# Recommender attention: sums picked on GpSimd, scores from one history per matmul

### What does this kernel compute?

```python
Q = target_item @ W_q                                   # 2048 x 128
K = jnp.einsum('bld,da->bla', history_sequence, W_k)
V = jnp.einsum('bld,da->bla', history_sequence, W_v)
scores = jnp.einsum('ba,bla->bl', Q, K) / SCALE         # 2048 x 200
scores = scores * mask[:, 0, :].astype(scores.dtype)
attention = jax.nn.relu(scores)
out = jnp.einsum('bl,bla->ba', attention, V)
out = out @ W_o + target_item
```

### What does the change do?

A score matmul now streams one history of 200 columns past a stationary that holds that row's g alone and zeros elsewhere; twice as many matmuls add into the same 200 columns of PSUM, and each row ends with its own scores. The selector on the mask and the maximum are gone: VectorE multiplies the scores with the mask once, and the relu moves to the copies in which ScalarE places the weights. The picking of each row's own sums leaves TensorE for GpSimd: one multiplication of the 640 columns of sums with a per-row pick, and four additions that fold ten groups into one; TensorE then transposes the result in one matmul (`turn_picked`), and `product` comes in the middle of the following window. The last window still uses `turn_sums`. The clear of `g_cols` at the start covers twice the columns, the result is added into `tgt_t` in place, and one PSUM bank serves all products.

```diff
-C_ID, C_OWN, C_SEL, C_END = 0, 128, 160, 162
+C_ID, C_OWN, C_PICK, C_END = 0, 128, 160, 170
...
-        g_cols = sb("g_cols", [P, 2, TILES, STEPS, 2, COLS])
+        g_cols = sb("g_cols", [P, 2, TILES, STEPS * PAIRS, COLS])
         tgt_t = sb("tgt_t", [P, B // 2])
-        outs = sb("outs", [P, B // 2])
         const = sb("const", [P, C_END])
         msk = sb("msk", [P, WINDOWS, L], I32)
-        msk_own = sb("msk_own", [P, 2, L])
-        masked = sb("masked", [P, 2, L])
+        msk_f = sb("msk_f", [P, L])
...
+        picked = sb("picked", [P, 2 * SQ])
...
-        ps_out = [bank("ps_out0"), bank("ps_out1")]
+        ps_out, ps_m = bank("ps_out"), bank("ps_m")
...
+            nc.gpsimd.memset(picked[:], 0.0).then_inc(picked_done, 1)
+            def pick_sums(w):
+                pool.wait_ge(sums_read, 2 * w + 2)
+                keep = const[:, C_PICK:C_PICK + 10].rearrange("p (k o) -> p k o", o=1).broadcast_to([P, 10, 2 * SQ])
+                flat = sums[:].rearrange("p k u c -> p k (u c)")
+                nc.gpsimd.tensor_tensor(flat, flat, keep, ALU.mult).then_inc(own_done, 1)
+                pool.wait_ge(own_done, w + 1)
+                flat = sums[:].rearrange("p k u c -> p (k u c)")
+                n = 2 * SQ
+                nc.gpsimd.tensor_tensor(flat[:, 0:5 * n], flat[:, 0:5 * n], flat[:, 5 * n:10 * n], ALU.add).then_inc(halved, 1)
+                pool.wait_ge(halved, w + 1)
+                nc.gpsimd.tensor_tensor(flat[:, 0:2 * n], flat[:, 0:2 * n], flat[:, 2 * n:4 * n], ALU.add).then_inc(quartered, 1)
+                pool.wait_ge(quartered, w + 1)
+                nc.gpsimd.tensor_tensor(flat[:, 0:n], flat[:, 0:n], flat[:, n:2 * n], ALU.add).then_inc(paired, 1)
+                pool.wait_ge(paired, w + 1)
+                pool.wait_ge(csum_done, w + 1)
+                nc.gpsimd.tensor_tensor(picked[:], flat[:, 0:n], flat[:, 4 * n:5 * n], ALU.add).then_inc(picked_done, 1)
+            pool.wait_ge(const_loaded, 16)
+            pick_sums(0)
+            with pool.Fori(1, WINDOWS - 1) as w:
+                pick_sums(w)
...
-                    flat = g_cols[rows, p].rearrange("p t s q c -> p t (s q c)")
+                    flat = g_cols[rows, p].rearrange("p t n c -> p t (n c)")
                     dst = bass.AP(flat.tensor, flat.offset + par * (COLS // 2),
-                                  [flat.ap[0], [STEPS * 2 * COLS, TILES], [COLS + 2, STEPS * 2], [1, 2]])
-                    last = nc.scalar.copy(dst, src.rearrange("p t (n i) -> p t n i", i=2))
+                                  [flat.ap[0], [STEPS * PAIRS * COLS, TILES], [COLS + 1, STEPS * PAIRS]])
+                    last = nc.scalar.copy(dst, src)
...
-                ge(act, masked_done, w)
+                ge(act, att_made, w)
                 src = (msk[:, w] if isinstance(w, int) else msk[:, bass.ds(w, 1)].rearrange("p o l -> p (o l)"))
-                for i in range(2):
-                    last = nc.scalar.activation(msk_own[:, i, :], src, ACT.Copy, scale=const[:, C_SEL + i:C_SEL + i + 1])
-                last.then_inc(msk_placed, 1)
+                nc.scalar.copy(msk_f[:], src).then_inc(msk_placed, 1)
...
-                    last = nc.scalar.copy(w_all[rows, :, :, :, g].rearrange("p j t u r -> p (j t u) r"),
-                                          ps_at[rows, 0:(JS + 1) * D].rearrange("p (n r) -> p n r", r=8))
+                    last = nc.scalar.activation(w_all[rows, :, :, :, g].rearrange("p j t u r -> p (j t u) r"),
+                                                ps_at[rows, 0:(JS + 1) * D].rearrange("p (n r) -> p n r", r=8), ACT.Relu)
...
-                ge(act, csum_done, w)
+                ge(act, picked_done, w + 1)
                 nc.scalar.copy(sums[:, :, u, :], ps_c[u][:, 0:SU].rearrange("p (k c) -> p k c", c=SQ)).then_inc(sums_read, 1)
...
-                act.wait_ge(csum_done, w + 1)
-                ge(act, product_done, w)
+                act.wait_ge(csum_done, w + 2)
+                ge(act, product_done, w + 1)
                 nc.scalar.copy(csum_t[:], ps_turn[0:2 * SQ, 0:P]).then_inc(csum_read, 1)
             def window(w, p, pair):
                 place_weights(w - 1)
+                read_csum(w - 2)
                 if not isinstance(w, int) or w < WINDOWS - 1:
                     place_g(w + 1, 1 - p)
                 place_mask(w, pair)
                 read_sums(w - 1, 0)
                 read_sums(w - 1, 1)
-                read_csum(w - 1)
...
-                nc.vector.tensor_tensor(masked[:].rearrange("p i l -> p (i l)"), ps[:, 0:2 * L],
-                                        msk_own[:].rearrange("p i l -> p (i l)"), ALU.mult).then_inc(masked_done, 1)
-                dve.wait_ge(masked_done, w + 1)
                 ge(dve, at_done, w)
-                nc.vector.tensor_tensor(att[:], masked[:, 0, :], masked[:, 1, :], ALU.max).then_inc(att_made, 1)
+                nc.vector.tensor_tensor(att[:], ps[:, 0:L], msk_f[:], ALU.mult).then_inc(att_made, 1)
                 dve.wait_ge(att_made, w + 1)
...
-            def add_target(w, p):
-                dve.wait_ge(product_done, w + 1)
+            def add_target(w):
+                dve.wait_ge(product_done, w + 2)
                 at = slice(w * HALF, (w + 1) * HALF) if isinstance(w, int) else bass.ds(w * HALF, HALF)
-                nc.vector.tensor_tensor(outs[:, at], ps_out[p][:, 0:HALF], tgt_t[:, at], ALU.add).then_inc(out_ready, 1)
+                nc.vector.tensor_tensor(tgt_t[:, at], ps_out[:, 0:HALF], tgt_t[:, at], ALU.add).then_inc(out_ready, 1)
...
-                for q in range(2):
+                for r in range(PAIRS):
                     for t in range(TILES):
-                        op = nc.tensor.matmul(ps[t * COLS:(t + 1) * COLS, 0:2 * L], g_cols[:, p, t, s, q, :],
-                                              hist[:, s, t, 2 * q:2 * q + 2].rearrange("p i l -> p (i l)"),
-                                              start=(s == first and q == 0), stop=(s == end and q == 1),
+                        op = nc.tensor.matmul(ps[t * COLS:(t + 1) * COLS, 0:L], g_cols[:, p, t, s * PAIRS + r, :], hist[:, s, t, r],
+                                              start=(s == first and r == 0), stop=(s == end and r == PAIRS - 1),
                                               tile_position=(0, t * COLS))
...
+            def turn_picked(w):
+                pe.wait_ge(picked_done, w + 2)
+                nc.tensor.matmul(ps_turn[0:2 * SQ, 0:P], picked[:], ident, start=True, stop=True).then_inc(csum_done, 1)
...
-            def product(w, p):
-                pe.wait_ge(csum_read, w + 1)
+            def product(w, last=False):
+                pe.wait_ge(csum_read, w + 2)
+                if last:
+                    pe.wait_ge(out_ready, w)
                 for h in range(2):
-                    op = nc.tensor.matmul(ps_out[p][:, 0:HALF], m_out[:, h].rearrange("c u o -> c (u o)"),
+                    op = nc.tensor.matmul(ps_out[:, 0:HALF], m_out[:, h].rearrange("c u o -> c (u o)"),
                                           csum_t[:].rearrange("c (m h r) -> c m h r", h=2, r=8)[:, :, h, :],
...
                 score(w, p, 0)
                 turn_weights(w - 1)
+                turn_picked(w - 2)
                 score(w, p, 1)
                 sum_first(w - 1, 1 - p, 0)
                 sum_second(w - 1, 1 - p, 0)
+                product(w - 2)
                 score(w, p, 2)
                 sum_first(w - 1, 1 - p, 1)
                 sum_second(w - 1, 1 - p, 1)
                 score(w, p, 3)
-                turn_sums(w - 1)
-                product(w - 1, 1 - p)
...
             turn_last_weights(1)
             sum_first(last, 1, 0, WINDOWS)
             sum_second(last, 1, 0)
-            turn_sums(last - 1)
+            turn_picked(last - 1)
             sum_first(last, 1, 1, WINDOWS + 1)
             sum_second(last, 1, 1)
-            product(last - 1, 0)
+            product(last - 1, True)
             turn_sums(last)
-            product(last, 1)
+            product(last, True)
...
-    c[p, C_SEL + p % 2] = 1
+    c[p, C_PICK + p % 8] = 1
+    c[p, C_PICK + 8 + p % 8 // PAIRS] = 1
```

More of the change, by code:

```diff
@@ L82, in attention_kernel @@
         scored = sem("scored")
-        msk_placed, masked_done = sem("msk_placed"), sem("masked_done")
+        msk_placed = sem("msk_placed")
         att_made, att_ready = sem("att_made"), sem("att_ready")
@@ L87, in attention_kernel @@
         ctx_done, sums_read = sem("ctx_done"), sem("sums_read")
+        own_done, halved, quartered, paired, picked_done = (sem(n) for n in (
+            "own_done", "halved", "quartered", "paired", "picked_done"))
         csum_done, csum_read = sem("csum_done"), sem("csum_read")
@@ L143, in _ @@
             sp.wait_ge(out_ready, WINDOWS - 1)
-            sp.dma_start(out[:, 0:B // 2 - HALF], outs[:, 0:B // 2 - HALF]).then_inc(out_stored, 16)
+            sp.dma_start(out[:, 0:B // 2 - HALF], tgt_t[:, 0:B // 2 - HALF]).then_inc(out_stored, 16)
```

(32 more changed lines are left out.)

### What did one profiled run look like?

The page is one execution under the profiler, slowest core; times in us unless marked ns, Lnnn a source line. Parts: engine busy times, 40 slices in busy tenths (PEclk is TensorE's granted clock), DMA queues, the critical chain, the costliest instruction groups (busy, mean ns, idle before and its releaser), DMA issues.

```text
span 273.9 us, 9502 instructions
## 1 busy us (share of the span) xinstructions
PE 234.2 (85%) x4176; PEld 134.5 (49%) x4176; DVE 245.1 (89%) x198; ACT 77.1 (28%) x190; POOL 3.8 (1%) x7
## 2 busy tenths in 40 slices
PE   2478797989989897998989898998979799898986
PEld 1113354564545554564545555465545555454564
DVE  0589899999999999999999999999999999999940
ACT  4013504114141512315141321415151231514231
POOL 5000000000000000000000000000000000000000
PEclk9999999999999999999999999999999999999999
DMA  7999999999999999999999999999999999999202
GB/s 246 426 436 421 425 429 423 417 425 425 425 424 430 419 428 422 428 423 430 424 424 428 428 424 422 426 431 425 421 426 436 419 422 426 421 437 422 115 2 77
DMA packets 11387, 107.92 MB, mean 394 GB/s; under 512 B 1392, under 2 KB 2800, under 8 KB 3312
## 3 DMA queue, kind: packets, MB, share of 16 engines
q1 hardware_dynamic: 11088, 107.22, 93.1%
q10 hardware_dynamic: 288, 0.54, 0.5%
HBM read 107.23 MB, written 0.52 MB: 393 GB/s over the span
## 4 chain that ended last, share of the span: by engine, by line
DMA 45%; DVE 22%; issue 20%; PE 10%; SPq 1%; DVEq 0%; ACT 0%
DMA hist<-history 45%; DVE turned L263 16%; PE ps_c L363 6%; DVE turned_rest L272 2%; PE ps_score L353 2%; DVE masked L285 1%; DVE att L291 1%; PE ps_turn L415 1%; SPq L103 1%; PE ps_out L425 0%; DVE outs L301 0%; SPq L116 0%; PE ps_c L378 0%; DVE turned L268 0%; PE ps_at L403 0%
## 5 line engine op out<-in xcount | busy, mean ns | idle before, releaser
L263 DVE STREAM_TRANSPOSE turned<-hist 128x3072 f32<-128x3072 f32 x62 | 208.4, 3362 | 9.6 <-DMA hist<-history 5.5
L353 PE MATMUL ps_score<-hist,g_cols 128*32 128x400 f32 x1024 | 103.9, 520 | 27.6 <-DMA hist<-history 27.4
L363 PE MATMUL ps_c<-turned,w_all 128*32 128x256 f32 x1536 | 89.1, 379 | 0.0
L363 PEld LDWEIGHTS ps_c<-turned,w_all 128*32 128x32 f32 x1536 | 50.5, 110 | 39.0 <-issue 11.9
L353 PEld LDWEIGHTS ps_score<-hist,g_cols 128*32 128x32 f32 x1024 | 30.0, 111 | 64.1 <-DMA hist<-history 31.3
L182 ACT COPY w_all<-ps_at 32x448 f32<-32x448 f32 x60 | 31.4, 524 | 47.6 <-PE ps_at L390 47.1
L198 ACT COPY sums<-ps_c 128x320 f32<-128x320 f32 x32 | 13.6, 426 | 89.4 <-PE ps_c L378 89.4
L415 PEld LDWEIGHTS ps_turn<-const,sums 128*64 128x64 f32 x256 | 16.1, 138 | 9.3 <-issue 9.1
L415 PE MATMUL ps_turn<-const,sums 128*64 128x16 f32 x256 | 17.7, 210 | 0.0
L272 DVE STREAM_TRANSPOSE turned_rest<-hist 128x128 f32<-128x128 f32 x64 | 17.3, 270 | 0.0
L390 PEld LDWEIGHTS ps_at<-const,att 128*32 128x32 f32 x720 | 14.1, 110 | 4.5 <-issue 3.5
(11 more groups left out here) (41 smaller groups left out, 54.3 us busy)
## 6 DMA issues: line engine op xcount, KB each, us to landing
hist<-history SPq DMA_DIRECT2D x63, 1600.0 KB, 11.5
hist<-history SPq DMA_DIRECT2D x2, 800.0 KB, 6.9
msk<-mask SPq DMA_DIRECT2D x8, 200.0 KB, 10.6
out<-outs SPq DMA_DIRECT2D x1, 480.0 KB, 2.5
tgt_t<-target_t ACTq DMA_DIRECT2D x1, 448.0 KB, 3.9
w_s<-weights SPq DMA_DIRECT2D x1, 128.0 KB, 2.4
const<-consts ACTq DMA_DIRECT2D x1, 81.0 KB, 2.6
tgt_t<-target_t SPq DMA_DIRECT2D x1, 64.0 KB, 3.7
```

Source lines behind the costliest of these rows:

```text
L263: nc.vector.transpose(turned[:, p * STEPS + s].rearrange("p n j c -> p n (j c)"), hist[:, s].rearrange("p t r l -> p (t r) l")[:, :, 0:MAI ...
L353: op = nc.tensor.matmul(ps[t * COLS:(t + 1) * COLS, 0:2 * L], g_cols[:, p, t, s, q, :], hist[:, s, t, 2 * q:2 * q + 2].rearrange("p i l -> ...
L363: nc.tensor.matmul(ps_c[u][t * COLS:(t + 1) * COLS, 0:CU], w_all[:, j, t, u].rearrange("p g r -> p (g r)"), turned[:, slots, t * PAIRS:(t ...
```

### What were the times without the change?

| | us |
|---|---|
| median of 3 runs (lowest to highest) | 276.3 (275.83 to 276.3) |
| the profiled execution, its own time | 275.73 |
| the profiled execution, its span in the trace | 273.9 |
| TensorE matmul (PE) busy | 234.2 (85%) |
| TensorE weight load (PEld) busy, overlaps PE | 134.5 (49%) |
| VectorE (DVE) busy | 245.1 (89%) |
| ScalarE (ACT) busy | 77.1 (28%) |
| GpSimd (POOL) busy | 3.8 (1%) |
| DMA, 107.92 MB, mean over the span | 394 GB/s |

### What was expected?

The history's loads, at DMA share 1.01 and 426 GB/s, were taken to pace the steady part, counted as 0. Tail terms 0.5 + 1.0 - 0.3, about 1.2 us, gave 275.1 us, 8 times in 10 between 273.6 and 277.2.

### Faster or slower?

Run time stayed within half a per cent, down by 0.44%.

| | us | ratio to the kernel before (95% interval) |
|---|---|---|
| before, median of 7 runs | 276.13 (275.76 to 276.98) | |
| after, median of 7 runs | 274.98 (274.43 to 275.61) | 0.9956 (0.9942 to 0.997) |
| the profiled execution after, its own time | 274.98, span 273.2 | |

The change makes the kernel 1.15 us faster by these medians. Busy times on the page after: PE 221.8 us, PEld 151.3, VectorE 239.7, ScalarE 71.3, GpSimd 53.8.

A forecast was written before the change was run, and what follows sets the result against it.

The forecast's parts named there:

- the sum's 1.2 us: Tail: 0.5 us from VectorE plus 1.0 from TensorE's picking less 0.3 of waiting, about 1.2 us gained.
- Nothing in the steady part: Middle windows: behind a saturated DMA, VectorE's saving of about 0.5 us per window shortens nothing; counted as 0.
- VectorE gains 0.5 us ahead of the last weights: Tail: the last score half on VectorE saves 0.5 us ahead of the last weights.
- TensorE's picking falls by 1.0 us, less a wait of a few tenths: Tail: 1.3 us of picking becomes a transposition of about 0.3, less a likely wait for GpSimd, counted as 0.3.
- The narrower scores cost nothing: Score matmuls, per window: the same columns stream; 32 records of 200 estimated at 1.4 us against 1.55.
- The strongest way to the other side: Every window: GpSimd's picking delays VectorE one for one, adding 1.2 us or so, near 293 us; slower overall got 0.16.

The follow-up runs named there:

- the score half alone: Kernel before with only the change's scores of one 200-column history per matmul, TensorE's ten picking matmuls kept; 275.4 us, ratio 0.9985.

### Why was the prediction right, and where its sum was not?

- **The main cause.** Behind the history's last load TensorE no longer stands still for VectorE: before, it waited 0.79 us for VectorE's products ahead of the last weights (its transposition of the last scores' weights) and later spent 1.31 us on the picking; after, it does not wait for VectorE and spends 0.36 us on a transposition in the picking's place, but waits 0.88 us for GpSimd's result. From the issue of the last load to the issue of the last store the kernel takes 25.64 us in place of 26.23, 0.59 us less, and 25.65 us in a second profile of the change. The steady part is left alone, as far as its rows can show. The measured gain was 1.15 us in one comparison (ratio 0.9956, by its interval 0.83 to 1.60 us) and 0.79 us in a second (0.997, 0.39 to 1.27 us). So 0.59 us agrees with the second and falls short of the first by at least 0.2 us, and no row shows where that comes from: the last load was issued at any time from 245.46 to 246.38 us in the eight profiles, the two of the change (245.67 and 246.20) on either side of the one before (245.82), so a gain or loss of a few tenths ahead of it can't be told from the spread between executions.

| kernel | gain by the medians, us | last load issued, last weights, last store issued | load to weights | weights to store | load to store |
|---|---|---|---|---|---|
| before | | 245.82, 261.23, 272.05 | 15.41 | 10.82 | 26.23 |
| the change | 1.15 | 245.67, 260.47, 271.31 | 14.80 | 10.84 | 25.64 |
| the change again | 0.79 | 246.20, 261.01, 271.85 | 14.81 | 10.84 | 25.65 |
| narrower scores alone | 0.47 | 246.38, 260.83, 271.65 | 14.45 | 10.82 | 25.27 |
| picking on GpSimd alone | 0.67 | 245.96, 261.52, 271.56 | 15.56 | 10.04 | 25.60 |
| the change, transposition moved behind half of the last sums | 1.67 | 245.46, 260.24, 270.14 | 14.78 | 9.90 | 24.68 |
| the change, a wide product of VectorE put back in the middle windows | 0.52 | 246.23, 261.04, 271.89 | 14.81 | 10.85 | 25.66 |
| the change, that product put back in the tail alone | 0.55 | 246.18, 261.41, 271.80 | 15.23 | 10.39 | 25.62 |

- **The forecast of 275.1 us,** 1.2 less than 276.3, was right: 274.98 was measured. The place of the gain, the tail, was right too. That the number came so near is in part luck: the sum's 1.2 us is twice the 0.59 us that the rows show, and its range, 273.6 to 277.2 us, would have held no gain at all as well.

- **"Nothing in the steady part."** Right, to within a few tenths of a microsecond. The DMA's share was full and its rate 426 GB/s from 92 to 124 us, before and after, while VectorE's work there fell from 31.09 to 30.51 us; four windows of loads take the same time (the groups of loads that begin at 148.65 and 211.19 us before begin at 148.26 and 210.78 after: 62.54 and 62.52 us). With 0.54 us of VectorE's work put back in each of 14 middle windows (31.09 us again) the kernel took 275.35 us, still below the 275.87 of the kernel before in that comparison. The Trainium skill, page "DMA: Bandwidth & Descriptors", section "Where 436 GB/s comes from", gives 435 GB/s as the ceiling of the 16 SBUF ports. The trace agrees: the 425 to 428 GB/s of all the runs from 92 to 124 us lies just below.

- **"VectorE gains 0.5 us ahead of the last weights."** Near the net, 0.61 us from the last load to the last weights, but as the difference of a gain twice that size and a loss that the forecast did not have. From the last scores to the last weights TensorE took 3.74 us before (257.49 to 261.23) and 2.76 us after (257.71 to 260.47), 0.98 us less. Three pairs of product and maximum stood in VectorE's way, behind window 14 (245.64 us) and behind each half of window 15 (253.66 and 260.01), with transposes between and no idle time in which to catch up; the forecast took one. Now TensorE's own sums set the start of the last weights. Against that, TensorE comes to the last scores 0.4 us after the load has landed, where it was 0.1 us before, because the multiplication by W_v W_o now lies in the middle of the window, 0.59 us ahead of the scores. With the narrower scores alone that multiplication stays at the window's end, TensorE is not late, and the whole 0.96 us shows. No run moves the multiplication alone, so this last step is read from the traces.

- **"TensorE's picking falls by 1.0 us, less a wait of a few tenths."** This is the term that failed: from the last weights to the last store the change takes 10.84 us, before 10.82. The work was sized well: five operations of GpSimd took 3.53 us from 261.24 to 264.77, against some 3.5 forecast, and TensorE's transposition 0.36 us in place of 1.31. The wait was not: 0.88 us, not 0.3. GpSimd begins when ScalarE has read the sums of the last window but one. That reading hangs on the last scores, 3.03 us behind them after (257.71 to 260.74) as 3.02 us before (257.49 to 260.51), so TensorE's lateness there goes straight on to GpSimd; and TensorE, earlier by 0.98 us behind the last scores, only came earlier to the same wait.

- **The two gains do not add.** This is what the forecast's sum missed. With the narrower scores alone the last load to the last store is 25.27 us, 0.96 less than before, and the kernel took 275.4 us (ratio 0.9985, 0.997 to 1.0); with the picking on GpSimd alone 25.60 us, 0.63 less, and 275.2 us (0.9978, 0.9964 to 0.9992); with both 0.59 less. With the picking alone TensorE already comes for GpSimd's result just as it is ready, so whatever brings TensorE forward ahead of it is lost: from the last scores to GpSimd's result it is 7.06 us in both kernels (257.96 to 265.02, 257.71 to 264.77). With the transposition moved behind half of the last sums, so that TensorE has 1.4 us of its own work while GpSimd finishes, the wait was gone, the stretch was 24.68 us, and the kernel took 274.2 us (0.9947, 0.9928 to 0.9965): now both gains show, 1.55 us, close to 0.96 and 0.63 together. The other way round, three of VectorE's wide products put back into the tail alone left it at 25.62 us, since the wait for GpSimd shrank from 0.88 to 0.45 us.

- **The narrower scores cost nothing,** as forecast, though not by its estimate of 1.4 us: 32 records of 200 columns took 1.56 us where 16 of 400 had taken 1.55. The weight loads of the scores doubled from 30.0 to 62.4 us of busy time, but they overlap the matmuls.

- **The strongest way to the other side,** GpSimd holding VectorE up one for one, to 293 us, did not come: VectorE's large transposes took 3,361 ns on average with GpSimd's picking alone and 3,375 ns with the narrower scores alone, where GpSimd is idle.

### What carries over to other kernels?

Where a saturated load stream paces the middle, read a change by the tail, from the last load to the last store, and add the gains of two engines there only if no engine meets the result of the other at one wait: a gain ahead of a fixed wait is only a longer wait. Moving work to an idle engine pays in a tail only as far as the waiting engine has something else to do meanwhile; here one moved line was worth more (0.96 us) than the whole change (0.59 us). And a time that moves by 0.3% is read more finely from a stretch of the trace between two fixed events than from medians, whose spread is of the same size. Take an event that the change can't move: counted from the last scores, which the change makes later, the gain looked like 0.96 us.

### What did the hardware show that was not expected?

GpSimd slowed only VectorE operations with both inputs in SBUF. In the change that is one: the small product took 192 ns on average before and 345 after, up to 742. The timeline after shows one such case, VectorE's product and GpSimd's addition beside it, and a later product with GpSimd idle:

```profile
42.81 0.86 POOL L169 TENSOR_TENSOR sums<-sums 128x320 f32<-128x320 f32 x1
42.98 0.74 DVE L322 TENSOR_TENSOR att_rest<-att,const 128x32 f32<-128x32 f32 x1
...
253.54 0.19 DVE L322 TENSOR_TENSOR att_rest<-att,const 128x32 f32<-128x32 f32 x1
```

The product begun at 42.98 ends at 43.72, 0.05 us after GpSimd's addition (43.67); the one without company takes 0.19 us. The product ahead of it, with one input in PSUM and the other in SBUF, had a median of 327 ns and took 367 at most, at 259.33 with GpSimd idle. In the kernel with the score half alone, without GpSimd's work, the small product was back at its old time (tile view: minimum, median, maximum in ns):

```profile
L290 DVE TENSOR_TENSOR att_rest<-att,const x17: 191/193/194, 26.1 to 260.1; 128x32 f32<-128x32 f32 x17
```

With the picking alone, VectorE's maximum of the two halves, which lies first behind the scores' product and has both inputs in SBUF, was the one that suffered: 442 ns on average, 648 at most, against 367 on average before; the small product took 210 ns on average.

The Trainium skill, page "SBUF — State Buffer", section "Who interferes with whom", states that a VectorE instruction with two SBUF inputs contends with a GpSimd instruction that reads SBUF. The rows above agree. How much of GpSimd's instruction is waited out they don't show: the product ends 0.05 us after the addition, though it takes 0.19 us by itself. Here it cost some 0.15 us per window of VectorE, in a stretch that the loads pace.

GpSimd's additions did not get cheaper in step with their columns: 0.86 us for 320, 0.46 for 128, 0.32 for 64. The last two of the fold cost 0.64 us for 128 columns together.
